# Weighted one-hot rows of 129 columns, compared with key numbers in three runs of 43

**Profiler page.** One profiled execution on the slowest core, in us unless ns is written; L12 is line 12 of the kernel. 1 busy time (PEld: TensorE's weight loads), 2 busy tenths in 40 slices (PEclk: granted clock), 3 DMA queues, 4 the chain that ended last, 5 costly groups with the idle time before them and its releaser, 6 DMA issues.

```text
span 9443.5 us, 158420 instructions
## 1 busy us (share of the span) xinstructions
PE 8012.8 (85%) x38200; PEld 6528.4 (69%) x38200; DVE 7150.1 (76%) x37984; ACT 5666.8 (60%) x10139; POOL 7018.0 (74%) x7254
## 2 busy tenths in 40 slices
PE   8888788888888888888898878888788888889866
PEld 6667676777767677676776767777676776767744
DVE  2677777777777877878778787777777777787765
ACT  3556555666656566565665656666566665656643
POOL 0777777777777777777777777777777777777777
PEclk8889889999999999999999999999999999999988
DMA  1334445455554555555455554555555455455555
GB/s 33 105 106 132 131 135 155 145 150 148 151 155 147 145 153 152 152 148 150 149 149 153 148 149 149 150 149 150 148 149 153 145 149 151 146 154 154 162 158 175
DMA packets 1023832, 1365.60 MB, mean 145 GB/s; under 512 B 632529, under 2 KB 763986, under 8 KB 1007122
## 3 DMA queue, kind: packets, MB, share of 16 engines
q0 software_dynamic: 347136, 948.38, 34.7%
q1 hardware_dynamic: 675730, 406.59, 15.0%
HBM read 1220.19 MB, written 135.00 MB: 144 GB/s over the span
## 4 chain that ended last, share of the span: by engine, by line
POOL 49%; PE 18%; issue 17%; DVE 9%; ACT 4%; DMA 1%; POOLq 1%; DVEq 0%; SPq 0%; ACTq 0%
POOL ring L533 49%; DVE ring L1490 2%; PE bank_a L610 2%; PE bank_u L730 2%; PE bank_c L610 2%; PE bank_d L760 1%; PE bank_b L622 1%; PE bank_c L642 1%; PE bank_s L697 1%; DMA ring<-in_experts,expert 1%; PE bank_d L774 1%; PE bank_a L651 1%; PE bank_b L651 1%; DVE half_u L1311 1%; DVE half L1306 1%
## 5 line engine op out<-in xcount | busy, mean ns | idle before, releaser
L533 POOL DMA_INDIRECT ring<-in_experts,expert x7232 | 7015.5, 970 | 2413.6 <-issue 2371.3
L1490 DVE CUSTOM_DVE_ANT_0 ring<-ring,tok 128x128 f32<-128x128 f32 x7232 | 1606.2, 288 | 581.2 <-DMA ring<-in_experts,expert 563.0
L1036 ACT ACTIVATE ring<-ring,val 128x128 f32<-128x128 f32 x3616 | 1138.9, 391 | 20.3 <-DVE val L1504 20.3
L730 PEld LDWEIGHTS bank_u<-ring,ident 128*128 128x128 f32 x7232 | 1037.8, 213 | 80.7 <-issue 40.2
L730 PE MATMUL bank_u<-ring,ident 128*128 128x128 f32 x7232 | 1063.9, 296 | 6.7 <-ACT ring L1036 6.0
L1027 ACT ACTIVATE gelu<-dot 128x16 f32<-128x16 f32 x452 | 97.5, 216 | 1367.2 <-DVE dot L1490 1364.4
L1513 DVE SCALAR_TENSOR_TENSOR acc<-ring,val,acc 128x128 f32<-128x128 f32 x3164 | 895.7, 346 | 14.6 <-DVE val L1504 2.5
L610 PEld LDWEIGHTS bank_a<-h,dw 128*128 128x128 f32 x3584 | 691.9, 193 | 223.4 <-issue 135.8
L610 PE MATMUL bank_a<-h,dw 128*128 128x256 f32 x3584 | 834.0, 385 | 8.8 <-issue 8.5
L610 PE MATMUL bank_c<-h,dw 128*128 128x256 f32 x3584 | 816.1, 379 | 0.0
L1058 ACT ACTIVATE staged<-bank_d 128x512 f32<-128x512 f32 x480 | 501.4, 1045 | 463.6 <-PE bank_d L784 457.6
(11 more groups left out here) (207 smaller groups left out, 15954.1 us busy)
## 6 DMA issues: line engine op xcount, KB each, us to landing
masks_d<-staged SPq DMA_DIRECT2D x120, 1024.0 KB
ring<-in_experts,expert POOLq DMA_INDIRECT x7232
mask<-masks_d SPq DMA_DIRECT2D x224, 512.0 KB
down<-in_down_t SPq DMA_DIRECT2D x448, 128.0 KB
up<-in_up_b SPq DMA_DIRECT2D x448, 128.0 KB
mask<-masks_d SPq DMA_DIRECT2D x32, 256.0 KB
staged<-in_down_t SPq DMA_DIRECT2D x32, 256.0 KB
staged<-in_up_b SPq DMA_DIRECT2D x32, 256.0 KB
```

The costliest lines, as they stand in the source:

```text
L533: pool.indirect_dma_start(ring[:, slot % RING, k, :], None, t["experts"], bass.IndirectOffsetOnAxis(ap=expert[:, g % 2, col:col + 1], axis=0),
L730: last = mm(bank_u[:, 0:DIM], ident[:, :], ring[:, slot % RING, k, DIM:2 * DIM], start=(head == 0 and k == ON_DVE), stop=(head == PH - 1 a ...
L1036: last = activate(up_row, up_row, ACT.Copy, scale=val[:, pair % 2, col:col + 1])
L1490: last = v.tensor_tensor_reduce(ring[:, r, k, 0:DIM], ring[:, r, k, 0:DIM], tok[:, g % 2, 0:DIM], 1.0, 0.0, ALU.mult, ALU.add, d[:, col:co ...
```

**Starting point.**

| | before |
|---|---|
| median of 3 runs | 9463.62 us (9447.54 to 9466.58) |
| profiled execution, its time and its span | 9445.59 us, 9443.5 us |
| TensorE matmul busy | 8012.8 us (85%) |
| VectorE busy | 7150.1 us (76%) |
| GpSimd busy | 7018.0 us (74%) |
| ScalarE busy | 5666.8 us (60%) |
| chain that ended last | GpSimd 49%, TensorE 18%, issue 17%, VectorE 9% |
| granted TensorE clock, mean | 0.919 |

**Task.**

```python
s, idx = jax.lax.top_k(sub_scores, K)                     # K = 8, twice per head
all_idx = (idx[:, :, 0, :, None] * E + idx[:, :, 1, None, :]).reshape(-1, H, K * K)
best_s, best_pos = jax.lax.top_k(all_scores, K)
indices = jnp.take_along_axis(all_idx, best_pos, axis=-1)
w_down, w_up = w_down_embed[indices], w_up_embed[indices]
x = jax.nn.gelu(jnp.einsum('nd,nhkd->nhk', q_tok, w_down))
vals = x * jax.nn.softmax(best_s, axis=-1)
out = jnp.einsum('nhk,nhkd->nd', vals, w_up)
```

**Patch.**

`hot_b` gets 129 columns in place of 128. Its source is a table of key numbers 0 to 128 that is laid out as three runs of 43 with one unused element after each, so the source of the instruction has the shape 3 x 43 and the destination is one run of 129. `hot_a` goes on reading one run of 128 numbers, now from a table of its own. The matmul reads the first 128 columns of `hot_b`.

```diff
+RUNS, RUN = 3, 43
+HOT = RUNS * RUN
...
-        key_iota = sb("key_iota", [P, NKEY])
+        key_iota = sb("key_iota", [P, RUNS, RUN + 1])
+        whole_iota = sb("whole_iota", [P, NKEY])
...
-        hot_b = sb("hot_b", [P, 2, 2, NKEY])
+        hot_b = sb("hot_b", [P, 2, 2, HOT])
...
-            pool.iota(key_iota[:, :], pattern=[[1, NKEY]], base=0, channel_multiplier=0,
+            pool.iota(whole_iota[:, :], pattern=[[1, NKEY]], base=0, channel_multiplier=0,
+                      allow_small_or_imprecise_dtypes=True)
+            pool.iota(key_iota[:, :, 0:RUN], pattern=[[RUN, RUNS], [1, RUN]], base=0, channel_multiplier=0,
                       allow_small_or_imprecise_dtypes=True)
...
-                              hot_b[:, j % 2, i, :], hot_a[:, j % 2, 2 * i:2 * i + 2, :], start=True, stop=True)
+                              hot_b[:, j % 2, i, 0:NKEY], hot_a[:, j % 2, 2 * i:2 * i + 2, :], start=True, stop=True)
...
-                step(v.tensor_tensor(hot_a[:, j % 2, :, :], key_iota[:, :].unsqueeze(1).broadcast_to([P, 4, NKEY]),
+                step(v.tensor_tensor(hot_a[:, j % 2, :, :], whole_iota[:, :].unsqueeze(1).broadcast_to([P, 4, NKEY]),
                                      col_a[:, 4 * seat:4 * seat + 4].unsqueeze(2).broadcast_to([P, 4, NKEY]), ALU.is_equal))
                 for i in range(2):
                     p = 2 * seat + i
-                    last = v.tensor_scalar(hot_b[:, j % 2, i, :], key_iota[:, :], col_bw[:, 0, p:p + 1],
+                    last = v.tensor_scalar(hot_b[:, j % 2, i, :], key_iota[:, :, 0:RUN], col_bw[:, 0, p:p + 1],
                                            col_bw[:, 1, p:p + 1], ALU.is_equal, ALU.mult)
```

**Forecast.** GpSimd's back-to-back gathers were taken to bound the kernel. With 65 to 137 us removed and little of VectorE's added 72 us reaching the end, it took 85 us off: 9380 us, range 9325 to 9445.

**Outcome.** The edit hardly moved the run time (-0.16%).

The changed kernel takes 9449.4 us (median of 20 runs, 9433.56 to 9457.49), the kernel before in 20 runs 9465.33 us. The ratio is 0.9984, with a 95% interval of 0.9977 to 0.9991: faster by about 16 us (9 to 22), where 85 us had been forecast. The profiled execution has a span of 9431.6 us, against 9443.5 us before.

The account below looks back on a forecast made before the run.

Parts of the forecast that it names:

- GpSimd's gathers bind the kernel: All 7,232 gathers stand back to back from 214 us to the end, about 0.30 us issue plus 970 ns each.
- The hot_b pair holds up GpSimd: At doubled-rate hot_b on VectorE: the overlapping gather took 1.25 us, the next 1.05 us, where 0.95 us is usual.
- upper bound of 192 us: Most the hot_b pairs could cost the gathers: 0.30 + 0.10 us for each of 480 pairs.
- A source of 3 x 43 and a destination of 129 run at the single rate and hold nothing: Changed hot_b on VectorE: outermost counts 3 and 129 were expected to end the doubled rate and its hold on gathers.
- 65 to 137 us, by the gathers after the last hot_b: Gain over 7,232 gathers at 9 to 19 ns each, from 951 and 961 ns after 8742 us against 970.
- 72 us more of VectorE reach the end hardly at all: Cost on VectorE: 75 ns for each of 960 hot_b instructions, mostly absorbed, as VectorE is 76% busy.
- the gathers wait for VectorE and the stall was never hot_b's, 9510 us: Strongest rival: the added 72 us of VectorE delay TensorE's sets and the ring's release; about 9510 us, slower given 0.07.

**Why the prediction was wrong.**

The main cause of the small result: the stall that the change was to remove was not hot_b's. The instruction just ahead of it, hot_a, reads two streams (operands of as many columns as the output) from SBUF and holds each gather that begins under it until hot_a ends; the change leaves hot_a as it was. All 266 gathers that began under hot_a in the kernel before were lengthened, by 253 ns in the mean, and 246 of 246 in the changed kernel, by 268 ns. With hot_a made from one stream in nearly the same time (679 against 688 ns, three of its four one-hot rows left out) the kernel went from 9451.73 to 9374.93 us on a second chip, and no gather under it was longer.

- **"GpSimd's gathers bind the kernel": right.** The sum of the gathers fell by 13.2 us and the span by 11.9 us; with hot_a from one stream the sum fell by 72.6 us and the time by 77 us.
- **"The hot_b pair holds up GpSimd": the step that failed.** The prediction read a 1.25 us gather that overlapped the hot_b pair and ended 0.30 us after it. The same gather overlapped hot_a, just ahead of the pair, and it ended 0.82 us after hot_a. One gather can't tell the two apart. The changed kernel can: hot_b's pair is longer by 0.12 us, and the gather still ends 0.82 us after hot_a. Doubled-rate hot_b does hold gathers, but few: in the kernel before 40 gathers were lengthened by it, and all that the pair caught cost 4.5 us; in the changed kernel 0.1 us. The upper bound of 192 us took 0.30 us of hold and 0.10 us on the next gather as the pair's: those were hot_a's, which cost 68.5 us over the kernel, and a dot product's, 16.1 us.
- **"A source of 3 x 43 and a destination of 129 run at the single rate and hold nothing": right.** 343 became 400 ns, where a hot_b of 224 columns in one run took 390 ns, and of 118 gathers that begin under hot_b one is longer, against 40 of 85. The Trainium skill, "VectorE: DVE Perf Modes", section "What auto-detection actually checks", asks for outermost counts both even or equal for two ports. The 57 ns by which hot_b grew longer with counts of 3 and 129 agree with it.
- **"65 to 137 us, by the gathers after the last hot_b": wrong for the same reason.** That late stretch has no hot_b, but no hot_a either (the last one began at 8741.0 us, the last hot_b at 8741.9), so its shorter gathers (951 and 961 ns) can't say which of the two lengthened the others. The gain per gather was 1.8 ns, from 7015.5 to 7002.3 us over 7,232, and not 9 to 19.
- **"72 us more of VectorE reach the end hardly at all": right**, though it was 57 ns x 960 = 55 us. GpSimd's waits for VectorE to free a slot (`acc`) came to 21.3 us before and 23.5 us after, none over 0.3 us.
- **The rival, "the gathers wait for VectorE and the stall was never hot_b's, 9510 us":** its second half was right; its first was not, by the same 21.3 and 23.5 us. The 9510 us was not worked out from rows: all of the 72 us on top of 9463.62 us would be 9536 us.

That the kernel got faster at all, as forecast, was for the most part luck: the hold that the prediction meant to remove gave 4.4 us of gather time. Where the rest of the 16 us came from: the longer hot_b pair moves the dot products that follow it, which also read two streams from SBUF, against the gather behind the one that hot_a held. Those gathers lost 16.1 us before and 1.1 us after, 15.0 us, more than the whole 13.2 us. A kernel with hot_b at the doubled rate and 390 ns long (224 columns) had 0.1 us there, and one with it at the single rate and 343 ns long (75 columns) had 17.2 us: it is the length. But the long pair at the doubled rate caught 13.0 us of gathers itself, and its 6 us of gain can't be told from none (ratio 0.9995, 0.9986 to 1.0004); the short pair at the single rate gained nothing (1.0000, 0.9991 to 1.0009). The reading that fits is that the change gains because its pair is longer and also holds nothing. The parts are measured in the traces; that they add up to the time is argued, not shown: gathers caught by `hit`, a compare of two SBUF streams elsewhere in VectorE's work, went the other way (67 to 120) and put back some 9 us.

**What to carry to other kernels.**

Before blaming one of two neighbours for a stall, count the event over all of the trace, and measure from each neighbour's end: the right one leaves a constant distance. A stretch in which a suspect is missing proves little where another thing is missing too. Where GpSimd's gathers set the time, look first at VectorE instructions with two operands in SBUF that are long: one stream from SBUF at the single rate or an operand in PSUM left the gathers alone here. One stream at the doubled rate held some, but cost 4.5 us where the two-stream hot_a cost 68.5.

**What the runs showed of the hardware.**

A gather is caught near its start only: it takes 0.945 us free, and 0.82 us from the end of the instruction that held it, so the hold acts within its first 0.125 us. In the kernel before, VectorE was idle 21 times at a gather's start and began hot_a 0.48 to 0.75 us later: none of these gathers was longer, and hot_a took its usual 680 to 686 ns. A hot_b at the doubled rate caught gathers in a part of its 343 ns only: of those that began in its first 0.1 us none of 37 was longer, of those that began 0.125 to 0.2 us into it 46 of 55. Of the 113 long reductions over the weighted sums (1.04 us, one stream from SBUF) 95 had a gather begin under them and none was longer, though these are the longest instructions of all; the length of an instruction counts only together with its streams. This agrees with the Trainium skill, "SBUF — State Buffer", section "SBUF: two separate sides", which lets VectorE instructions at a two-port rate, or with two inputs from SBUF against a GpSimd instruction that reads SBUF, lock the port pair that the two engines share. By that section whichever starts first has the pair for its whole instruction; the trace differs, as those 21 began inside a gather and did not wait for its end.

The hold goes the other way as well, late in a gather and for the doubled rate: with hot_a made from one stream, doubled-rate hot_b took 362 ns in the mean, 343 before. All 193 of them that began 0.45 to 0.65 us after a gather's start ended 0.99 us after that start, so that they took up to 544 ns; at the single rate 177 in the same place took 398 ns in the mean and 402 at most.
